# A two-layer graph network on eight cores: the last block's sums in even banks, the final norm by pieces, biases as stored rows, squares shared between two engines

## The chip, the cores and the metric

The kernel runs on all 8 NeuronCores of one Trainium2 chip. Each core owns 1250 of the 10000 nodes and computes its rows of the output from inputs in HBM; the cores exchange nothing. The metric is the device time of the slowest core in microseconds. Each core has TensorE (PE; its weight loads are shown apart as PEld), VectorE (DVE), ScalarE (ACT), GpSimd (POOL) and SyncE (SP). They run their own instruction lists and wait for each other on semaphores. Transfers are done by 16 DMA engines for each core and are issued by SP, POOL and ACT.

## What is computed

`x` and `item_feat` are 10000 x 128, `adj` is 10000 x 10000 (400 MB), all float32.

```python
# first layer
h = item_feat @ W_item.T + b_item
b = x @ W_user.T + b_user
x1 = layernorm(x + relu(adj @ h + b))
# second layer: the weights are a function of each entry of adj
msg = x1 @ W + B
w = where(adj < 1, exp(-(1/adj - 1)**2 / 0.5), 0)
out = layernorm(x1 + w @ msg)
```

Each core needs `x1` of all nodes, since every message goes to every row, and it computes all of it. So it reads the whole of `adj` once for the first layer, and its own 1250 columns of the transposed matrix serve both layers.

## The kernel before

**Tiles and blocks.** The nodes are numbered so that a core's own 1250 come last. Rows of the transposed `adj` (the nodes that are summed over) are cut in 79 tiles of 128 (a few are shorter: one of 46, one of 98). Columns (the nodes whose sum is built) are cut in eight blocks of 1024, a ninth, last block of 558, and the own columns. A *unit* is what one transfer brings into one of 7 `raw` buffers: two tiles of a wide block (128 x 2048), three tiles of the last block (128 x 1674), or one tile of the own columns (128 x 1250). There are 427 units, numbered in the order of their work; the last block holds numbers 391 to 426, of which 8 are own units.

**The work on a unit.** float32 is split in two parts that PE multiplies at full rate. ACT copies `raw` to `high` (L664, 3 buffers), DVE subtracts, `low = raw - high` (L827), and PE makes three passes over the unit: `high` with `feat_high` (L879), `high` with `feat_low` (L883), `low` with `feat_high` (L888). In a pass PE makes one matmul for each tile and each PSUM bank, and each loads its weights anew. A wide block adds up in two banks of 512 columns (`stream`). The last block's 558 columns add up in the same two banks, 384 in the first and 174 in the second, since the first three of its five tiles of nodes have 384 and the other two 128 + 46. The own columns add up in banks of 512, 512 and 226 (`first_own`, `both_own`). ACT may write `high` of unit x only when PE is done with unit x - 3, SP may load unit x when PE is done with x - 7.

**The second layer's weights.** For each of 79 tiles, w of 1250 columns is computed in place: DVE masks (L822), ACT takes the logarithm (L657) and exp(-log) (L653), the reciprocal. Then comes the square: either on ACT (L649, `(w - 1)^2`, then exp in L641) or on DVE (L811, `(w - 2) * w`, then exp with another bias in L644). Before, the uses read together with their own unit (`direct`, `early`) alternate between both, while the ten late ones (`reread`: tiles 69 to 73 and 64 to 68, loaded a second time by POOL) have the square on DVE. An *apply* (L923) multiplies a tile's messages by its weights in float32: 512, 512 and 226 columns, added up in `second_own` and half of `both_own`.

**The order.** `Plan.place_stages` lists for each unit x which stages each engine does beside it; each engine walks x from 0 to the end and runs the stages of x in a fixed order of the code. So the order within each engine is fixed when the kernel is built. Near the end of the last block stand the own rows' norm and messages (L708 to L803), then, behind unit 426: the sums of the last block (ACT L612, DVE L740), an apply, the turn into rows (L935), the products (L946), five applies of weights stored earlier, and the last five applies (tiles 64 to 68), whose weights are finished by ACT and DVE meanwhile.

**The tail.** When all 79 applies are done (`applied` = 79), ACT and DVE copy the sums out of three banks, PE turns them into ten tiles of rows (L976), DVE takes statistics of all ten (L708, L713, L716), ACT logarithm and exp (L672, L674), DVE one Newton step (L720 to L726) and the normalising (L839), and SP stores in four transfers (L541).

**The start.** SP's queue holds in this order: `w_item`, the first items, `b_item`, the first unit, items, units. Both biases are stored as 128 numbers and spread to 128 partitions by a transfer that reads the same 512 bytes for each; `b_msg` is issued by ACT at unit 2 behind `w_user` and `w_msg`.

## Time and profile before

| | |
|---|---|
| median of 3 runs | 1384.16 us (1381.18 to 1390.26) |
| the profiled execution | 1378.6 us |
| its span on the slowest core (4) | 1376.6 us |
| spans of the eight cores | 1368.2 to 1376.6 us |
| PE busy | 1328.8 us, 97% |
| DVE busy | 1148.6 us, 83% |
| ACT busy | 1066.0 us, 77% |
| read from HBM | 421 MB, 309 GB/s over the span |

The profile is one execution on the slowest core. Busy times are of instructions; a matmul's end is modelled, so starts are the better ruler for PE. "PEclk" is the share of full clock that PE was granted. In a timeline a row may merge several instructions of one kind (x6), and "[1.93 <-DVE low L827]" says that the engine stood idle 1.93 us before and that DVE's `low` ended it.

### The profile page before, as it was taken

The numbers are of one execution on the slowest core, as the hardware profiler recorded it, in microseconds if no ns is written. First come the engines' busy times: TensorE is split into PE (matmuls) and PEld (weight loads), VectorE is DVE, ScalarE is ACT, GpSimd is POOL, SyncE is SP. The second block draws the span as 40 slices with busy tenths as digits, with TensorE's granted clock in tenths as the row PEclk, the third lists the DMA queues.
The fourth block names the chain that finished last, engine by engine and source line by source line (L and its number), as shares of the span: only waits on it lengthen the run. The fifth ranks groups of instructions, "written<-read, shape, count | busy, mean of one in ns | idle before, by whom it ended". The sixth has DMA issues, their size and how long they took to land.

```text
span 1376.6 us, 14894 instructions; the slowest of 8 cores (1368.2 to 1376.6 us)
## 1 busy us (share of the span) xinstructions
PE 1328.8 (97%) x5920; PEld 1045.6 (76%) x5920; DVE 1148.6 (83%) x994; ACT 1066.0 (77%) x782; POOL 23.3 (2%) x49
## 2 busy tenths in 40 slices
PE   6899989999999999999999999999999999999996
PEld 5667777777877777777777777778777777788883
DVE  4778889888888899888988898889888988888974
ACT  3656777887878888888878888888788888889852
POOL 1000000000000000000000000000000000000000
PEclk9999999999999999999999999999999999999998
DMA  9999999999999999999989999999989999878840
GB/s 251 329 318 338 321 334 322 326 305 332 330 320 319 325 347 318 345 320 341 335 313 312 344 330 333 328 332 337 329 298 323 339 334 335 297 262 287 295 149 19
DMA packets 68869, 425.87 MB, mean 309 GB/s; under 512 B 7918, under 2 KB 9808, under 8 KB 28864
## 3 DMA queue, kind: packets, MB, share of 16 engines
q1 hardware_dynamic: 63440, 406.07, 87.5%
q0 software_dynamic: 4784, 18.66, 4.4%
q8 instruction: 47, 0.77, 0.2%
q10 hardware_dynamic: 576, 0.20, 0.2%
q14 instruction: 22, 0.18, 0.0%
HBM read 421.05 MB, written 3.84 MB: 309 GB/s over the span
## 4 chain that ended last, share of the span: by engine, by line
PE 84%; DMA 8%; DVE 4%; ACT 2%; issue 1%; SPq 0%; DVEq 0%; ACTq 0%
PE stream L879 20%; PE stream L888 20%; PE stream L883 20%; PE second_own L923 10%; DMA raw<-adj 8%; PE first_own L888 3%; PE first_own L879 3%; PE first_own L883 2%; PE both_own L923 2%; DVE low L827 2%; ACT high L664 1%; PE spare L946 1%; PE stream L902 1%; PE both_own L888 1%; PE both_own L883 1%
## 5 line engine op out<-in xcount | busy, mean ns | idle before, releaser
L827 DVE TENSOR_TENSOR low<-raw,high 128x2048 fp32r<-128x2048 f32 (+2 forms) x427 | 884.2, 2082 | 186.3 <-ACT high L664 185.2
L664 ACT ACTIVATE high<-raw 128x2048 fp32r<-128x2048 f32 (+2 forms) x427 | 742.8, 1744 | 248.7 <-PE stream L888 168.7
L879 PE MATMUL stream<-high,feat_high 128*128 128x512 f32 (+4 forms) x1422 | 390.0, 397 | 19.5 <-ACT high L664 12.3
L888 PE MATMUL stream<-low,feat_high 128*128 128x512 f32 (+4 forms) x1422 | 371.0, 384 | 6.5 <-DVE low L827 6.4
L883 PE MATMUL stream<-high,feat_low 128*128 128x512 f32 (+4 forms) x1422 | 369.2, 382 | 0.0
L879 PEld LDWEIGHTS stream<-high,feat_high 128*128 128x128 f32 (+2 forms) x1422 | 257.0, 190 | 75.3 <-ACT high L664 21.0
L888 PEld LDWEIGHTS stream<-low,feat_high 128*128 128x128 f32 (+2 forms) x1422 | 259.5, 189 | 65.7 <-DVE low L827 16.2
L883 PEld LDWEIGHTS stream<-high,feat_low 128*128 128x128 f32 (+2 forms) x1422 | 261.8, 189 | 52.2
L923 PE MATMUL second_own<-weights,msg 128*128 128x512 f32 x256 | 120.8, 594 | 0.0
L822 DVE SCALAR_TENSOR_TENSOR weights<-raw 128x1250 f32<-128x1250 f32 x66 | 95.9, 1453 | 0.0
L657 ACT ACTIVATE weights<-weights 128x1250 f32<-128x1250 f32 x69 | 85.2, 1235 | 2.3 <-DVE weights L822 2.1
L653 ACT ACTIVATE weights<-weights 128x1250 f32<-128x1250 f32 x69 | 85.1, 1233 | 0.0
L923 PEld LDWEIGHTS second_own<-weights,msg 128*128 128x128 f32 x256 | 45.4, 189 | 34.0 <-issue 30.8
L888 PE MATMUL first_own<-low,feat_high 128*128 128x512 f32 (+2 forms) x158 | 50.5, 401 | 5.5 <-DVE low L827 5.4
L811 DVE SCALAR_TENSOR_TENSOR weights<-weights 128x1250 f32<-128x1250 f32 x36 | 52.3, 1453 | 0.9 <-ACT weights L653 0.9
L879 PE MATMUL first_own<-high,feat_high 128*128 128x512 f32 (+2 forms) x158 | 52.9, 416 | 0.0
L883 PE MATMUL first_own<-high,feat_low 128*128 128x512 f32 (+2 forms) x158 | 50.0, 398 | 0.0
L923 PEld LDWEIGHTS both_own<-weights,msg 128*128 128x128 f32 x128 | 24.3, 190 | 30.6 <-issue 30.6
L644 ACT ACTIVATE weights<-weights 128x1250 f32<-128x1250 f32 x36 | 44.5, 1236 | 0.9 <-DVE weights L811 0.9
L641 ACT ACTIVATE weights<-weights 128x1250 f32<-128x1250 f32 x33 | 40.7, 1234 | 0.0
L649 ACT ACTIVATE weights<-weights 128x1250 f32<-128x1250 f32 x33 | 40.7, 1232 | 0.0
L923 PE MATMUL both_own<-weights,msg 128*128 128x226 f32 x128 | 34.9, 354 | 0.0
(134 smaller groups left out, 626.5 us busy)
## 6 DMA issues: line engine op xcount, KB each, us to landing
raw<-adj SPq DMA_DIRECT2D x312, 1024.0 KB, 9.4
raw<-adj SPq DMA_DIRECT2D x78, 625.0 KB, 8.5
raw<-adj SPq DMA_DIRECT2D x25, 837.0 KB, 6.9
x_blk<-x_t POOLq DMA_DIRECT2D x8, 512.0 KB, 10.6
over<-adj POOLq DMA_DIRECT2D x6, 625.0 KB, 11.1
early_weights<-weights POOLq DMA_DIRECT2D x5, 625.0 KB, 10.7
raw<-early_weights SPq DMA_DIRECT2D x5, 625.0 KB, 3.9
y<-item_t POOLq DMA_DIRECT2D x10, 256.0 KB, 8.9
```

The lines of the kernel that those rows point to most:

```text
L641: nc.scalar.activation(w, w, ACT.Exp, scale=-2.0).then_inc(weighted, 1)
L644: nc.scalar.activation(w, w, ACT.Exp, bias=-2.0, scale=-2.0).then_inc(weighted, 1)
L653: nc.scalar.activation(w, w, ACT.Exp, scale=-1.0).then_inc(inverted, 1)
L657: nc.scalar.activation(w, w, ACT.Ln, bias=TINY).then_inc(logged, 1)
L664: nc.scalar.activation(high[x % HALVES][0:rows, 0:cols], raw[x % RAW][0:rows, 0:cols], ACT.Copy).then_inc(high_ready, 1)
L811: nc.vector.scalar_tensor_tensor(w, w, 2.0, w, ALU.subtract, ALU.mult).then_inc(dve_squared, 1)
L822: nc.vector.scalar_tensor_tensor(w, r, 1.0, r, ALU.is_lt, ALU.mult).then_inc(masked, 1)
L827: nc.vector.tensor_tensor(low[x % RAW][0:rows, 0:cols], raw[x % RAW][0:rows, 0:cols], f32(high[x % HALVES][0:rows, 0:cols]), ALU.subtract) ...
L879: nc.tensor.matmul(acc, feat_high[0:TILE[t], t, :], move_high[0:TILE[t], i * wide_all + at:i * wide_all + at + wide], start=starts and i = ...
L883: nc.tensor.matmul(acc, feat_low[0:TILE[t], t, :], move_high[0:TILE[t], i * wide_all + at:i * wide_all + at + wide], start=False, stop=Fal ...
L888: last = nc.tensor.matmul(acc, feat_high[0:TILE[t], t, :], move_low[0:TILE[t], i * wide_all + at:i * wide_all + at + wide], start=False, s ...
L923: last = nc.tensor.matmul(sums_own(2, j), message(t), w[0:TILE[t], at:at + wide], start=i == 0 and j < 2, stop=i == TILES - 1, skip_group_ ...
```

## The change

1. **Banks.** The last block's 558 columns add up in 280 and 278 columns instead of 384 and 174. The turn, statistics, product and messages still go by three and two tiles of nodes, which now straddle the banks, so the turn waits for both sums.
2. **Squares.** Of the ten late uses of weights, the odd ones that start more than four units before the end (uses 69, 71, 73 and 75) have their square on ACT instead of DVE.
3. **Tail.** The last five applies go bank by bank instead of tile by tile. When a bank is complete, ACT copies it, PE turns it between applies of the next, and statistics, scale, normalising and store go by these three pieces (4, 4 and 2 tiles). Piece 1 is normalised by ACT (`w * rstd + shift`, with the shift computed by one more DVE operation).
4. **Biases.** `b_item` and `b_msg` are stored as 128 equal rows of 512 bytes, and each partition reads its own.

```diff
+        self.BANKS = []
+        for wide in self.WIDTH:
+            first = BANK if wide == self.WIDE else (wide + 2) // 4 * 2
+            self.BANKS.append([(0, first), (first, wide - first)])
...
+        self.BY_PART = self.applied_in[-(self.FIRST_OWN - self.FIRST_LAST):]
...
-        self.act_squares = [kind != "reread" and u % 2 == 1 for u, (kind, _, _) in enumerate(self.uses)]
+        self.act_squares = [x < end_x - 4 and u % 2 == 1 for u, (_, _, x) in enumerate(self.uses)]
...
-            return [(stream[j][:, 0:wide], at, wide) for _, j, at, wide, _ in pl.chunks[2 * b:2 * b + 2]]
+            return [(stream[j][:, 0:wide], at, wide) for j, (at, wide) in enumerate(pl.BANKS[b])]
...
-            sync.dma_start(b_item_bc[:], b_item.rearrange("(a d) -> a d", a=1).to_broadcast([P, D])).then_inc(b_item_loaded, 16)
+            sync.dma_start(b_item_bc[:], b_item).then_inc(b_item_loaded, 16)
...
-                    act.dma_start(b_msg_bc[:], b_msg.rearrange("(a d) -> a d", a=1).to_broadcast([P, D])).then_inc(consts_loaded, 16)
+                    act.dma_start(b_msg_bc[:], b_msg).then_inc(consts_loaded, 16)
...
-            act.wait_ge(applied, TILES)
+            def out_copy(j):
+                at, wide, _ = pl.OWN_PARTS[j]
+                act.wait_ge(part_summed[j], 1)
+                nc.scalar.activation(z_t[:, at:at + wide], sums_own(2, j), ACT.Copy).then_inc(z_copied[j], 1)
...
             act.wait_ge(own_product, 1)
...
+            out_copy(0)
+            out_rstd0(0)
+            out_copy(1)
+            out_copy(2)
+            out_rstd0(1)
+            act.wait_ge(out_shift_ready, 1)
+            for p, i, _, _, rows in own_tiles_of(1):
+                last = nc.scalar.activation(res[0:rows, p, :], out_bank[1][0:rows, i * D:(i + 1) * D], ACT.Identity,
+                                            bias=n_shift[0:rows, p:p + 1], scale=n_rstd[1][0:rows, p:p + 1])
+            last.then_inc(out_ready[1], 1)
+            out_rstd0(2)
...
                 for t in pl.stage("apply", x):
+                    if t in pl.BY_PART:
+                        continue
...
-                    pe.wait_ge(y_ready, n + 1)
+                    pe.wait_ge(y_ready, 2 * BLOCKS if n >= CHUNKS - 2 else n + 1)
...
+            def apply_part(tiles, j):
+                at, wide, _ = pl.OWN_PARTS[j]
+                for t in tiles:
+                    pe.wait_ge(msg_ready, made_by[t])
+                    pe.wait_ge(weighted, use_of[t] + 1)
+                    ends = t == pl.BY_PART[-1]
+                    last = nc.tensor.matmul(sums_own(2, j), message(t), weights_of(use_of[t])[0:TILE[t], at:at + wide],
+                                            start=False, stop=ends, skip_group_check=True)
+                    if ends:
+                        last.then_inc(part_summed[j], 1)
...
+            apply_part(pl.BY_PART, 0)
+            apply_part(pl.BY_PART[:2], 1)
+            out_turn(0)
+            apply_part(pl.BY_PART[2:], 1)
+            apply_part(pl.BY_PART[:3], 2)
+            out_turn(1)
+            apply_part(pl.BY_PART[3:], 2)
+            out_turn(2)
```

On DVE each of the three pieces does what the norm did before for all ten tiles: statistics, aggregates, variance, four operations of the Newton step, and (pieces 0 and 2) the normalising.

**The order of instructions.** First DVE ahead of the `low` of unit 417, in the last block (`low_53`: the number names a buffer; `over_20_60` is a place in memory where one tile's weights stand). Before:

```order
L794 TENSOR_SCALAR x_own<-spare,n_meanvar,n_rstd 128x128 [waits n_rstd_ready]
L794 TENSOR_SCALAR x_own<-spare,n_meanvar,n_rstd 128x128 x3
L794 TENSOR_SCALAR x_own<-first_own,n_meanvar,n_rstd 128x128 x5
L794 TENSOR_SCALAR x_own<-first_own,n_meanvar,n_rstd 98x128
L811 SCALAR_TENSOR_TENSOR over_20_60<-over_20_60 128x1250 [waits inverted]
L827 TENSOR_TENSOR low_53<-raw,high 128x1674 [waits high_ready]
```

Now:

```order
L833 TENSOR_SCALAR x_own<-spare,n_meanvar,n_rstd 128x128 [waits n_rstd_ready]
L833 TENSOR_SCALAR x_own<-spare,n_meanvar,n_rstd 128x128 x3
L833 TENSOR_SCALAR x_own<-first_own,n_meanvar,n_rstd 128x128 x5
L833 TENSOR_SCALAR x_own<-first_own,n_meanvar,n_rstd 98x128
L866 TENSOR_TENSOR low_53<-raw,high 128x1674 [waits high_ready]
L861 SCALAR_TENSOR_TENSOR over_0_56<-over_0_56 128x1250 [waits weights_loaded73]
```

The square (L811) is gone from this place; `low` follows the own rows' normalising.

The same place on ACT, from the exp of the weights ahead on. Before:

```order
L644 ACTIVATE weights<-weights 128x1250 [waits dve_squared]
L653 ACTIVATE over_20_60<-over_20_60 128x1250 [waits logged]
L664 ACTIVATE high<-raw 128x1674 [waits multiplied,raw_loaded4]
L657 ACTIVATE over_20_61<-over_20_61 128x1250 [waits masked]
L664 ACTIVATE high<-raw 128x1674 [waits multiplied,raw_loaded5]
L644 ACTIVATE over_20_60<-over_20_60 128x1250 [waits dve_squared]
```

Now:

```order
L667 ACTIVATE weights<-weights 128x1250 [waits dve_squared]
L676 ACTIVATE over_20_60<-over_20_60 128x1250 [waits logged]
L687 ACTIVATE high<-raw 128x1674 [waits multiplied,raw_loaded4]
L672 ACTIVATE over_20_60<-over_20_60 128x1250 [waits inverted]
L680 ACTIVATE over_20_61<-over_20_61 128x1250 [waits masked]
L687 ACTIVATE high<-raw 128x1674 [waits multiplied,raw_loaded5]
L664 ACTIVATE over_20_60<-over_20_60 128x1250 [waits act_squared]
```

One square (L672) has come in between two `high` copies (L664 before, L687 now), and the exp of these weights (L664 now, L644 before) waits for ACT's own square instead of DVE's. Uses 69, 73 and 75 have the same change.

Second the tail on PE, from the last two of the last five applies on. Before:

```order
L923 MATMUL second_own<-over_10_58,msg 128x512 x2
L923 MATMUL both_own<-over_10_58,msg 128x226
L923 MATMUL second_own<-over_30_62,msg 128x512 x2
L923 MATMUL both_own<-over_30_62,msg 128x226
L976 MATMUL first_own<-ident,y 128x128
L976 MATMUL first_own<-ident,y 98x128
L976 MATMUL stream<-ident,y 128x128 x8
```

Now, the last five applies whole:

```order
L1038 MATMUL second_own<-weights,msg 128x512 x2
L1038 MATMUL second_own<-over_0_57,msg 128x512
L1038 MATMUL second_own<-over_10_58,msg 128x512
L1038 MATMUL second_own<-over_30_62,msg 128x512
L1038 MATMUL second_own<-weights,msg 128x512 x2
L1046 MATMUL stream<-ident,y 128x128 x4
L1038 MATMUL second_own<-over_0_57,msg 128x512
L1038 MATMUL second_own<-over_10_58,msg 128x512
L1038 MATMUL second_own<-over_30_62,msg 128x512
L1038 MATMUL both_own<-weights,msg 128x226 x2
L1038 MATMUL both_own<-over_0_57,msg 128x226
L1046 MATMUL stream<-ident,y 128x128 x4
```

Before, three matmuls belong to one tile; now the first bank is complete after five matmuls, and the turns of the first two pieces (L1046) stand between applies of later banks.

## Rows read from the trace of the kernel before

**Rows 1.** The cores: span, mean granted clock.

```profile
core 3: 1368.2 us, clock 0.990
...
core 4: 1376.6 us, clock 0.991
```

**Rows 2.** Stretches of core 4: length, busy of each engine (instructions), clock, DMA share, GB/s.

```profile
0.00:10.00 10.00, 2.05 (x8) 1.78 (x8) 1.11 (x6) 1.91 (x2) 1.53 (x8) 1.00 0.80 111
200.00:250.00 50.00, 47.60 (x205) 36.99 (x204) 45.00 (x47) 41.67 (x33) 0.54 (x1) 0.97 0.99 327
250.00:1208.00 958.00, 956.35 (x4151) 752.52 (x4149) 827.37 (x625) 784.94 (x555) 4.77 (x9) 1.00 0.96 326
1208.00:1340.00 132.00, 127.26 (x714) 109.01 (x715) 112.66 (x146) 108.00 (x96) 5.76 (x11) 0.97 0.75 252
```

**Rows 3.** The same view of core 3, its first 10 us.

```profile
0.00:10.00 10.00, 2.05 (x8) 1.78 (x8) 1.55 (x6) 1.99 (x3) 1.53 (x8) 1.00 0.67 181
```

**Rows 4.** DMA issues: queue, kind, count, size, us from issue to landing.

```profile
w_item_sb<-w_item_t SPq DMA_DIRECT2D x1, 64.0 KB, 1.9
b_item_bc<-b_item SPq DMA_DIRECT2D x1, 64.0 KB, 6.6
...
b_msg_bc<-b_msg ACTq DMA_DIRECT2D x1, 64.0 KB, 19.0
```

**Rows 5.** PE timeline, passes: start, us, line, operation (first shape named), records.

```profile
1198.85 1.07 PE L879 MATMUL stream<-high,feat_high 128*128 128x512 f32 x4
1199.75 1.07 PE L883 MATMUL stream<-high,feat_low 128*128 128x512 f32 x4
...
1268.59 0.64 PE L883 MATMUL first_own<-high,feat_low 128*128 128x512 f32 x2
...
1269.17 0.63 PE L888 MATMUL first_own<-low,feat_high 128*128 128x512 f32 x2
...
1270.59 1.03 PE L883 MATMUL stream<-high,feat_low 128*128 128x384 f32 x6
1271.45 1.03 PE L888 MATMUL stream<-low,feat_high 128*128 128x384 f32 x6
```

**Rows 6.** The same timeline: PE's two halts in the last block.

```profile
1230.66 0.84 PE L888 MATMUL first_own<-low,feat_high 128*128 128x512 f32 x2 [1.93 <-DVE low L827]
...
1302.12 1.34 PE L888 MATMUL stream<-low,feat_high 128*128 128x384 f32 x6 [1.95 <-DVE low L827]
```

**Rows 7.** Timelines of ACT (first two rows) and DVE in the last block.

```profile
1260.96 1.25 ACT L664 ACTIVATE high<-raw 128x1250 fp32r<-128x1250 f32 x1 [2.01 <-PE stream L888]
...
1338.17 0.88 ACT L612 ACTIVATE x_blk<-stream,b_user_col 128x384 f32<-128x384 f32 x2 [9.51 <-PE stream L888]
...
1278.42 1.46 DVE L811 SCALAR_TENSOR_TENSOR over<-over 128x1250 f32<-128x1250 f32 x1
...
1298.82 1.44 DVE L811 SCALAR_TENSOR_TENSOR over<-over 128x1250 f32<-128x1250 f32 x1
1300.18 1.89 DVE L827 TENSOR_TENSOR low<-raw,high 128x1674 fp32r<-128x1674 f32 x1
```

**Rows 8.** Timeline of the last applies and the tail, all engines.

```profile
1352.57 1.88 PE L923 MATMUL second_own<-weights,msg 128*128 128x512 f32 x4
...
1354.20 1.25 ACT L644 ACTIVATE over<-over 48x1250 f32<-48x1250 f32 x1 [1.52 <-DVE over L811]
...
1354.67 1.88 PE L923 MATMUL second_own<-weights,msg 128*128 128x512 f32 x4
...
1363.46 0.36 ACT L670 ACTIVATE y<-both_own 128x226 f32<-128x226 f32 x1 [8.02 <-PE both_own L923]
...
1366.37 1.68 DVE L708 BATCH_NORM_STATS2 n_stats<-stream 128x6 f32<-128x128 f32 x8 [2.21 <-PE stream L976]
...
1369.28 0.17 DVE L716 TENSOR_SCALAR n_var<-n_meanvar 128x10 f32<-128x10 f32 x1
...
1370.80 2.64 DVE L839 TENSOR_SCALAR raw<-stream,n_meanvar,n_rstd 128x128 f32<-128x128 f32 x8
```

87 lines of the change are left out of this document (59 added, 28 removed).

## The prediction

> **What bounds the kernel now.** Start with the cores [rows 1]: all eight run nearly alike, the slowest (core 4) 8.4 us longer than the fastest (core 3), and all are granted 0.99 of the full clock. So one core's story serves, and the slowest core sets the time. Next come the stretches of core 4 [rows 2]. From 250 to 1208 us PE is busy 956.35 of 958 us; nothing of the change lies there. What it touches is the ends. In the first 10 us the DMA engines are 0.80 busy yet move only 111 GB/s, where later stretches show 327; up to about 250 us they are 0.99 busy and PE has gaps (2.4 us of the last 50), and the chain of waits runs through transfers of `raw`. There the DMA bounds. In the last block (1208 to 1340 us) PE idles 4.7 of 132 us. After that come a few applies and the final norm.
>
> **The biases.** Both of the page's bias loads move 64 KB, like `w_item`, but they read one row 128 times [rows 4]. `w_item` lands in 1.9 us; `b_item`, next but one in the same queue, takes 6.6; `b_msg` 19.0, behind two others in its own queue. On core 3, whose broadcast went better, the first 10 us moved 181 GB/s [rows 3], 0.70 MB more than core 4 [rows 2]; at 327 GB/s that is 2.1 us of a DMA that bounds until 250 us. The first load of `raw` is queued right behind `b_item`. With 128 stored rows I expect `b_item` near the landing of `w_item`, so even core 3 gains about 1 us and core 4 about 2.1 + 1 = 3 us. Since the slowest core then is another that gains less, I take **2.5 us**. Bounds: 0 if the row count is not the cause, and 4.7 (6.6 minus 1.9, all of it moved to `raw`) at the top.
>
> **The banks.** One pass over a three-tile unit of the last block is six matmuls, 384 and 174 columns in turn, 3 x 558 = 1674 columns. Passes follow each other in 0.86 us (1270.59 to 1271.45 in [rows 5]). In the wide blocks four matmuls of 512 columns take 0.90 us (1198.85 to 1199.75 in [rows 5]), 0.225 to 0.226 each, of which 512 columns at 2.4 GHz are 0.213: 13 ns stay per matmul. By that price six matmuls of 280 and 278 would take 0.698 + 6 x 0.013 = 0.776 us. The difference is 0.085 us per pass. Why the short one costs more: 0.86 / 3 = 0.287 for a pair, less 0.173 for the 384, leaves 0.114 for 174 columns, which want only 0.086. A pass over an own unit (512, 512, 226) takes 0.58 (1268.59 to 1269.17 in [rows 5]); less 2 x 0.226 that leaves 0.128 for 226, which want 0.107. So a matmul seems never shorter than some 0.114 to 0.128 us, the time in which the next weights come in; 278 columns want 0.129 and lie just above. The last block has 79 tiles, three passes each, 79 three-tile passes in sum: 79 x 0.085 = **6.7 us of PE work**. Ends: 0 if the floor is a fixed cost of each matmul, 6.7 if the columns rule.
>
> The Trainium skill ("TensorE: Matmul & The Clock Gate", section LDWEIGHTS) puts a weight load at its columns over 1.2 GHz, 107 ns for 128; by it the short matmul would lose 21 ns, and the sum would be 237 x 0.021 = 5.0 us, an estimate. The trace shows 28 ns lost.
>
> **What of that reaches the end.** PE is not always what comes last. It stands idle for DVE's `low` of an own unit before 1230.66 (1.93 us) and of a stream unit before 1302.12 (1.95 us) [rows 6], and behind each halt matmuls run at 1.2 GHz for a while: two of an own unit take 0.84 us behind the first, 0.63 elsewhere [rows 5, 6]. The granted clock of the whole stretch is 0.97 [rows 2], 0.03 x 132 = 4 us of full clock gone, some 2 us a halt. A faster PE only waits longer there. Ahead of the first halt lie five three-tile units (15 passes, 1.3 us); DVE and ACT, which get a buffer when PE is done with it, come at most two units' gain earlier. I take 0.4 of the 1.3.
>
> Between the halts lie 14 more units, 3.6 us of PE work. The second halt ends when DVE gets to `low` at 1300.18, which stands right behind a square of the weights at 1298.82 [rows 7]. Here the shared squares count: two of the four that move stood on DVE ahead of that place, at 1278.42 and 1298.82 [rows 7]. The second removes 1300.18 - 1298.82 = 1.4 us of the wait directly. The rest of DVE's row ahead hangs on ACT: ACT waited 2.01 us for PE before 1260.96 [rows 7] and its timeline then shows no gap up to the own norm; with PE 0.4 + 5 x 0.255 = 1.7 us earlier that start moves by 1.7, but the first square, now on ACT ahead of the later `high` copies, takes 1.2 of it (an operation of 1250 elements, 1.25 at most [rows 8]). So 1.4 + 0.5 = **1.9 us** at 1302. PE reaches that wait 0.4 + 3.6 = 4.0 us earlier, so the halt gets longer (about 4 us), and the clock falls behind it as now.
>
> From 1302 to the end of the block: one pass of the halted unit, six three-tile units and four single tiles, 23 passes, 2.0 us. At the third unit behind the halt DVE comes last once more, and the third square, gone from behind that unit's `low`, gives most of it back. I take **1.8**. Block: 1.9 + 1.8 = **3.7 us**. ACT has room for its four added squares: it waits 9.51 us for the block's end before 1338.17 [rows 7]. Ends: 0 if the banks bring nothing and the squares cancel; 7 if the halts shrink too.
>
> The one added wait, both sums before the first turn, is hidden: an apply of 2.1 us stands on PE between the block's end and the turn. SP's and POOL's instructions stay in their order; no other edit moves anything ahead of the tail.
>
> **The tail.** Let T be the start of the first of the last five applies, 1352.57 [rows 8]. Now: an apply takes 2.10 us (the next starts 1354.67), the last ends at 1363.4 = T + 10.9, copy and transposes until 1366.37, statistics 2.91 for ten tiles (to 1369.28), variance to scale 1.52 (to 1370.80), normalising 0.33 a tile (2.64 for 8), then about 2.5 us of stores until 1376.6: T + 24.0.
> After: of the 2.10 us for 1250 columns, 512 columns take 0.86 and 226 take 0.38, in proportion. Part 0 is summed at T + 4.3, plus 0.2 to drain; ACT copies in 0.6 (between the 0.36 of 226 columns [rows 8] and twice that), while PE does two more, to T + 6.0; four transposes, 0.5, and DVE starts at T + 6.6. Its piece: 4 x 0.29 + 1.52 + 4 x 0.33 = 4.0, T + 10.6. PE goes on: 3 x 0.86 + 3 x 0.38 to T + 10.2, transposes of part 1 to T + 10.8, two more and those of part 2 to T + 12.5. DVE's piece 1 is scaled at T + 10.8 + 1.16 + 1.52 + 0.2 (the added shift) = T + 13.7; ACT normalises four tiles at 0.28 each (between 0.21 for a tiny operation and 0.36), T + 14.8, with piece 2's logarithm queued behind it; DVE's statistics of piece 2 are hidden there. Then 1.3 + 2 x 0.33 = T + 16.8, and stores 2.5: T + 19.3. Gain 4.7; I take **4.6**. PE needs the last tile's weights 5 us sooner, at T + 3.4 = 1356.0; they are ready at 1354.20 + 1.25 = 1355.45 [rows 8], both hanging on the block's end, so 0.5 us of cover remains. Ends: 2.5 if a wait of 2 us opens there, 5.5 if ACT and DVE overlap better.
>
> **Sum:** 2.5 + 3.7 + 4.6 = 10.8 us, 11 from 1378.6 of the profiled execution, that is 1367.6. That execution lies 5.6 below the median of 1384.16, so the same 11 from the median: **1373 us**.
>
> **Rivals.**
> A, the forecast: chance 0.50, own range 1368 to 1378.
> B, the bank gain comes through whole, since DVE and ACT get their buffers earlier than I reckon and one halt shrinks (some 2 us with its clock): 2.5 + 6.7 + 4.6 = 13.8, 1370. For it: ACT waits for PE at 1260.96. Against: both halts are DVE's. 0.18.
> C, no gain from the banks: each matmul has a floor by itself, or columns alone set the time. Then the block gives about 1.4 + 0.4 from the squares: 8.9 us, 1375. Against: [rows 5]. 0.10. The Trainium skill ("TensorE: Matmul & The Clock Gate", section on the back-to-back issue gap) has columns over 2.4 GHz plus 2.5 ns, 237.5 ns for either split; by that rule case C holds. The trace disagrees, with 287 ns for the pair.
> D, the slow broadcast is the eight cores' rush on the memory and not the one row: no gain at the start, 8.3 us, 1376. For it: core 3 had it fast with the same row. 0.14.
> E, the last tile's weights come late for the pieces: by 4 us, since ACT and DVE make them after the block in one row: 7 us, 1377. 0.05.
> F, slower: ACT's four squares. ACT runs without a gap from 1260.96 to 1289. If its lead over PE were gone, each square would stop PE for 1.14 us and cost some 1.9 more by the clock: 4 x 3.1 = 12.4 lost, the bank gain swallowed; with 2.5 and 4.6 gained, 5.3 slower, 1389. It decides once ACT's `high` lands later than PE's last pass of the unit before. 0.03.
>
> **Numbers.** The range 1365 to 1380 takes in A to E, the bounds of the start (0 to 4.7) and the spread of the runs. A measurement of this kernel can tell about 1% (13.8 us) from no change. Faster by more than that needs B or a start worth 5: 0.28. Within 1%: 0.69. Slower: 0.03.
>
> **What would show it.** Start: `b_item` landing near 2 us, over 180 GB/s in the first 10 us on every core, the first `high` copy before 10 us. Banks: passes of 0.78 us. Halts: PE idle before the own unit near 2.8 us and before the stream unit near 4 us; `low` there 2 us earlier beyond the start's gain. Squares: ten weights' squares after the direct ones, four on ACT. Tail: 19.3 us from T to the end of the span. Wrong it would be above all if PE's halts changed by more than 1 us, or the start moved nothing.

## The result, and the profile after

The changed kernel took **1378.0 us** (median of 19 runs, 1374.6 to 1407.5), the kernel before, timed beside it, 1383.5 (19 runs, 1379.3 to 1390.3). The ratio is 0.9959, with a 95% interval of 0.9942 to 0.9976: 5.7 us faster (3.3 to 8.0), inside the 1% that the prediction called no change. The forecast was 11 us. The time lies in the predicted range, 5 us above its number. Three of the 19 runs (1395.4 us and above) were in a slower state of the chip and are left out of the ratio.

Timed again on two chips (2 and 3 in the table below), beside the kernel before at 1378.9 on both, the same kernel took 1368.4 and 1368.6 us: 0.9930 (0.9917 to 0.9944) and 0.9918 (0.9885 to 0.9950). There the forecast of 11 us was met to within a microsecond (10.5 and 10.3 between the medians). So two questions are open after the result: where did 5 us stay in the first measurement, and did the terms of the sum hold one by one?

In the profiled execution of the changed kernel core 3 is the slowest. The cores stand closer together than before [rows 1], and the first 10 us move 173 to 186 GB/s on all eight, where four of them moved 111 to 123 before [rows 2]. The fences show the spans; the stretches of core 3 (length, busy time of PE, PEld, DVE, ACT and POOL with instructions, clock, DMA share, GB/s); and the landings of the small loads.

```profile
core 1: 1368.8 us, clock 0.993
...
core 3: 1373.4 us, clock 0.989
```

```profile
0.00:10.00 10.00, 2.05 (x8) 1.78 (x8) 1.55 (x6) 1.91 (x2) 1.53 (x8) 1.00 0.76 176
...
10.00:250.00 240.00, 219.03 (x968) 170.66 (x969) 188.85 (x153) 159.57 (x115) 11.27 (x21) 0.96 1.00 320
...
250.00:1208.00 958.00, 955.54 (x4138) 749.55 (x4137) 824.87 (x623) 785.22 (x553) 4.77 (x9) 1.00 0.99 326
1208.00:1340.00 132.00, 124.24 (x723) 105.13 (x722) 110.71 (x144) 113.25 (x102) 5.76 (x11) 0.96 0.81 259
```

```profile
w_item_sb<-w_item_t SPq DMA_DIRECT2D x1, 64.0 KB, 2.0
b_item_bc<-b_item SPq DMA_DIRECT2D x1, 64.0 KB, 4.1
b_msg_bc<-b_msg ACTq DMA_DIRECT2D x1, 64.0 KB, 16.8
```

**Where the profiled execution lost 5 us.** The row from 10 to 250 us tells it: the DMA engines are busy all the time and move 320 GB/s; on the other seven cores it is 320 to 322. In the profile of the same kernel on the second chip this stretch of the slowest core reads:

```profile
10.00:250.00 240.00, 218.92 (x975) 169.11 (x976) 191.35 (x154) 161.47 (x116) 11.27 (x21) 0.99 1.00 326
```

There the eight cores move 325 to 330 GB/s. The DMA bounds this stretch, so 321 instead of 327 in 240 us is some 4.5 us. The first `high` of the last block (unit 391) starts at 1203.9 us in the mean of the cores, against 1198.6 in the profile before and 1197.9 on the second chip; from there to the end the changed kernel takes the same time in both, 167.1 and 167.5 us. So what this execution lost lies ahead of everything that the change touches but the first 10 us, in the rate at which the memory delivered. Why it delivered less there is not settled.

This explains the profile, not the ratio. Between the first measurement and the other two the medians differ by 9.6 us for the changed kernel (1378.0 and 1368.4), but also by 4.6 for the kernel before (1383.5 and 1378.9). Slowness that strikes both drops out of the ratio; the profile of the kernel before shown here, at 327 GB/s and 1378.6 us, is of an execution that had none of it. Why the changed kernel lost 5 us more than the kernel before is not shown by any run. One trace of it is on record: in the 16 runs of the ratio the cores lie 8.8 us apart in the mean (standard error 1.2), against 5.2 and 5.0 on chips 2 and 3, so in this measurement the cores were not drawn together as they were there.

The last block in the changed kernel, PE's timeline (core 3; columns as in [rows 5, 6]):

```profile
1233.41 1.22 PE L946 MATMUL first_own<-low,feat_high 128*128 128x512 f32 x2 [2.71 <-DVE low L866]
...
1274.58 0.93 PE L937 MATMUL stream<-high,feat_high 128*128 128x280 f32 x6
1275.36 0.94 PE L941 MATMUL stream<-high,feat_low 128*128 128x280 f32 x6
...
1298.40 1.04 PE L946 MATMUL stream<-low,feat_high 128*128 128x280 f32 x6
1299.48 1.04 PE L937 MATMUL stream<-high,feat_high 128*128 128x280 f32 x6
...
1304.22 1.56 PE L946 MATMUL stream<-low,feat_high 128*128 128x280 f32 x6 [2.93 <-DVE low L866]
...
1316.36 1.05 PE L946 MATMUL stream<-low,feat_high 128*128 128x280 f32 x6 [1.09 <-DVE low L866]
```

A pass now follows the last in 1275.36 - 1274.58 = 0.78 us, as predicted. The halts of [rows 6] have grown from 1.93 and 1.95 us to 2.71 and 2.93, and a third one has opened, which lasted 0.3 us before (the kernels with all squares on DVE have one more, of 0.4 to 0.5 us, a unit later). A table of the halts on all eight cores, read from their timelines (us of idle time before the pass with `low`):

| kernel | own unit (first) | unit 417 (second) | third |
|---|---|---|---|
| before | 1.91 to 1.94 | 1.95 to 1.96 | 0.26 to 0.32 |
| changed | 2.67 to 2.71 | 2.91 to 2.93 | 1.01 to 2.63 (seven cores) |
| banks alone | 2.67 to 2.71 | 3.71 to 3.74 | 1.04 and 2.63 on two cores, on the others none |

The tail of the changed kernel, all engines:

```profile
1352.95 1.88 PE L1038 MATMUL second_own<-weights,msg 128*128 128x512 f32 x4
...
1354.61 1.25 ACT L667 ACTIVATE over<-over 48x1250 f32<-48x1250 f32 x1 [1.52 <-DVE over L850]
...
1357.70 0.60 ACT L692 ACTIVATE y<-second_own 128x512 f32<-128x512 f32 x1 [1.84 <-PE second_own L1038]
1359.35 0.60 PE L1046 MATMUL stream<-ident,y 128*128 128x128 f32 x4
...
1359.99 0.89 DVE L875 BATCH_NORM_STATS2 n_stats<-stream 128x6 f32<-128x128 f32 x4 [5.41 <-PE stream L1046]
...
1364.54 0.89 DVE L875 BATCH_NORM_STATS2 n_stats<-stream 128x6 f32<-128x128 f32 x4 [0.37 <-PE stream L1046]
...
1367.55 1.51 ACT L709 ACTIVATE raw<-stream,n_shift,n_rstd 128x128 f32<-128x128 f32 x4 [1.03 <-DVE n_shift L893]
...
1368.94 0.21 ACT L697 ACTIVATE n_log<-n_var 128x2 f32<-128x2 f32 x1
...
1370.22 0.73 DVE L897 TENSOR_SCALAR raw<-first_own,n_meanvar,n_rstd 128x128 f32<-128x128 f32 x2
```

With T = 1352.95 the span ends at T + 20.5 instead of T + 24.0 [rows 8].

### The profile page after: what moved, and what is told of

The parts are those of the page before. It is cut to its first block, busy times and chain, and to the rows that moved or that the text cites. A ratio compares the mean times of both kernels' runs of the same rounds, so it can differ in the third digit from the quotient of the medians.

```text
span 1373.4 us, 14917 instructions; the slowest of 8 cores (1368.8 to 1373.4 us)
## 1 busy us (share of the span) xinstructions
PE 1326.8 (97%) x5920; PEld 1040.9 (76%) x5920; DVE 1144.0 (83%) x996; ACT 1074.8 (78%) x795; POOL 23.3 (2%) x49
## 4 chain that ended last, share of the span: by engine, by line
PE 78%; DMA 11%; DVE 5%; ACT 4%; issue 2%; SPq 0%; DVEq 0%; ACTq 0%
PE stream L937 19%; PE stream L946 18%; PE stream L941 18%; DMA raw<-adj 11%; PE second_own L983 8%; PE first_own L946 2%; DVE low L866 2%; PE first_own L937 2%; ACT high L687 2%; PE first_own L941 2%; PE both_own L983 2%; PE spare L1006 1%; PE stream L960 1%; PE second_own L1038 1%; DVE weights L861 1%
## 5 line engine op out<-in xcount | busy, mean ns | idle before, releaser
L687 ACT ACTIVATE high<-raw 128x2048 fp32r<-128x2048 f32 (+2 forms) x427 | 743.0, 1745 | 248.7 <-DMA raw<-adj 146.5
L983 PE MATMUL second_own<-weights,msg 128*128 128x512 f32 x248 | 116.9, 594 | 0.0
L664 ACT ACTIVATE weights<-weights 128x1250 f32<-128x1250 f32 x34 | 42.0, 1234 | 0.0
L672 ACT ACTIVATE weights<-weights 128x1250 f32<-128x1250 f32 x34 | 41.9, 1233 | 0.0
L946 PEld LDWEIGHTS first_own<-low,feat_high 128*128 128x128 f32 (+2 forms) x158 | 23.9, 191 | 13.4 <-DVE low L866 10.2
## 6 DMA issues: line engine op xcount, KB each, us to landing
x_blk<-x_t POOLq DMA_DIRECT2D x8, 512.0 KB, 10.8
```

What stands on the lines that cost most here:

```text
L664: nc.scalar.activation(w, w, ACT.Exp, scale=-2.0).then_inc(weighted, 1)
L687: nc.scalar.activation(high[x % HALVES][0:rows, 0:cols], raw[x % RAW][0:rows, 0:cols], ACT.Copy).then_inc(high_ready, 1)
L946: last = nc.tensor.matmul(acc, feat_high[0:TILE[t], t, :], move_low[0:TILE[t], i * wide_all + at:i * wide_all + at + wide], start=False, s ...
L983: last = nc.tensor.matmul(sums_own(2, j), message(t), w[0:TILE[t], at:at + wide], start=i == 0 and j < 2, stop=i == TILES - 1, skip_group_ ...
```

## The experiments

To tell the parts apart the span is cut at instructions that every version has: the first `high` of the last block (unit 391), the `low` of the unit behind the second halt (417), and ACT's copy of the block's sums (x_blk). "Block" is from unit 391's `high` to the sums, "tail" from the sums to the end of the span. Means over the eight cores, one profile each; the times and ratios are of the timed runs. The five profiles that share the old block have it at 135.3 to 136.0, so smaller differences between blocks need the cores one by one.

| kernel (chip) | time, us | ratio to before | unit 391, mean (last) | block | tail |
|---|---|---|---|---|---|
| before (profile shown) | | | 1198.6 (1201.8) | 135.6 | 38.2 |
| changed (profile shown) | 1378.0 | 0.9959 | 1203.9 (1205.5) | 132.3 | 34.8 |
| rows alone (1) | 1375.7 | 0.9973 | 1197.9 (1200.0) | 135.3 | 38.2 |
| all but rows (1) | 1372.3 | 0.9951 | 1199.6 (1203.4) | 132.6 | 34.8 |
| tail alone (1) | 1375.7 | 0.9977 | 1199.9 (1202.8) | 135.8 | 34.8 |
| banks alone (1) | 1376.5 | 0.9982 | 1199.5 (1203.2) | 133.1 | 37.6 |
| changed (2) | 1368.4 | 0.9930 | 1197.9 (1200.8) | 132.7 | 34.8 |
| all but rows (2) | 1372.1 | 0.9955 | 1199.0 (1202.7) | 132.5 | 34.8 |
| rows alone (2) | 1375.4 | 0.9976 | 1197.3 (1199.6) | 135.6 | 38.1 |
| changed, squares as before (2) | 1369.3 | 0.9931 | 1196.9 (1199.6) | 133.1 | 34.8 |
| changed (3) | 1368.6 | 0.9918 | 1197.0 (1199.7) | 132.9 | 34.8 |
| changed, two more edits (3) | 1366.7 | 0.9899 | 1197.1 (1199.7) | 131.5 | 34.3 |
| stored rows, first one read (3) | 1376.7 | 0.9974 | 1196.7 (1201.4) | 136.0 | 38.0 |
| banks of 332 and 226 alone (3) | 1376.1 | 0.9974 | 1197.8 (1203.5) | 133.7 | 37.6 |

The kernel before took 1379.0, 1378.9 and 1378.9 us on chips 1, 2 and 3.

### Each part by itself

**The rows alone**, the kernel before with

```diff
-            sync.dma_start(b_item_bc[:], b_item.rearrange("(a d) -> a d", a=1).to_broadcast([P, D])).then_inc(b_item_loaded, 16)
+            sync.dma_start(b_item_bc[:], b_item).then_inc(b_item_loaded, 16)
```

and the same for `b_msg`.

> The kernel before with the two biases stored as 128 rows and nothing else. Theory S (the stored rows let transfers run faster and so disturb the DMA-bound first 250 us and the well-filled middle no more than before; the slower middle in the profile after was chance): the first high copy near 10 us on every core, the last block's first high copy within 1 us of the kernel before on the mean of the cores, total 0 to 3 us less. Theory R (all eight cores now start in step and read the same addresses range at the same time, or HBM serves them worse): first high copy near 10 us too, but the last block begins 3 to 5 us later than before on the mean of the cores, total 1 to 4 us more. The last block and the tail take the times of the kernel before (136 and 38.4 us).

Measured: 3.3 us between the medians, ratio 0.9973 (0.9963 to 0.9984), and unit 391 at 1197.9: as S says, not R.

**All but the rows**, the changed kernel with that edit undone.

> The changed kernel with the biases read from one row again. Last block and tail as in the changed kernel (132.3 and 34.8 us on the mean of the cores). Theory S: total 0 to 3 us above the changed kernel, ratio to before 0.995 to 0.998. Theory R: total 2 to 4 us below the changed kernel, ratio 0.992 to 0.994, and the last block begins near 1199 us (mean of the cores), not 1204.

Measured: 6.7 us, ratio 0.9951 (0.9938 to 0.9963). The ratio is S's, but the time is 5.7 us below the changed kernel's in the first measurement and unit 391 starts at 1199.6, as R says. So this run, set against another measurement, does not decide between them.

**The tail alone**, the kernel before with the third part of the change.

> The kernel before with the last five applies and the final norm by pieces alone (banks 384 and 174, late squares on DVE, biases from one row). From the last block's sums to the end: 34.8 us as in the changed kernel, 3.6 less than before, if the pieces alone make it; ratio 0.997. If the evener banks or the squares had a part in it (the weights of the last tiles come from ACT and DVE), it lies between 35.5 and 38.

Measured: 3.3 us, ratio 0.9977 (0.9966 to 0.9987). The tail takes 34.8 us, so the pieces alone make it.

**The banks alone**, the kernel before with the table `BANKS`, its uses and the wait for both sums.

> The kernel before with banks of 280 and 278 alone. Passes over three-tile units of 0.78 us. Theory of the prediction (both halts in the last block are DVE's and eat the gain, the squares give 1.4 us of it back): the block takes 136 less about 2 us, with PE idle longer before the own unit and before unit 417. Rival (the banks alone bring what the changed kernel shows, the squares nothing): 3.3 us less. Tail 38.4 us. Ratio 0.998.

Measured: 2.6 us, ratio 0.9982 (0.9973 to 0.9991). The block is 2.5 us shorter, with longer halts, nearer to the theory's 2 than to the rival's 3.3.

The tail's and the banks' gains make 5.9 us; with the squares it is 6.7. The rows on top of that would be 10. On this chip the parts promised about what the prediction had summed, and the whole had brought 5.7 in the measurement of the result.

### Do the parts add up?

**The changed kernel again**, unedited, on a chip where its parts are timed too.

> The changed kernel itself, beside the same kernel without the stored bias rows and the kernel before with the rows alone, all on one chip. On the chip of the first four experiments the rows alone brought 3.7 us (0.9973) and everything but the rows 6.8 us (0.9951), 10.5 in sum, while the changed kernel, on another chip, brought 5.7 (0.9959) and reached the last block 3 to 5 us late. Theory S (the two chips, or chance, made that difference; the parts add up): ratio to before 0.9915 to 0.9940, 1.0 to 4.0 us below the kernel without the rows, start of unit 391's high at 1197 to 1200 us in the mean of the cores. Rival R (the rows help alone, but together with the rest, or in general, they cost the stretch before the last block what they gave at the start): within 1 us of the kernel without the rows or above it, unit 391's high at 1200 us or later, both with the same block (132.3 to 132.6 us) and tail (34.8 us).

> The changed kernel with the biases loaded as before (one row read 128 times), again, for the comparison with the whole change on one chip. Both theories: block 132.6 us and tail 34.8 us (they hang on nothing of the memory), ratio to before 0.994 to 0.997. Theory S: 1.0 to 4.0 us slower than the whole change. Rival R: within 1 us of the whole change, or faster than it.

> The kernel before with the stored bias rows alone, again. It tells whether the 3.7 us of its first run (2.2 to 5.1 by the interval) hold. Theory S: ratio 0.996 to 0.9985, that is 2 to 5.5 us; first high between 9.7 and 10.6 us on all cores, where before half the cores start at 11.8 or later. Rival R: ratio above 0.9985; the early starts are lost again by unit 391, whose high starts within 1 us of before in the mean.

Measured: the whole change 1368.4 us, without the rows 1372.1, the rows alone 1375.4, before 1378.9. The rows bring 3.5 us by themselves and 3.7 on top of the rest, and unit 391 starts at 1197.9; theory S holds and R falls. On the third chip the whole change brings 10.3 us again.

What the rows change is best seen in the timed runs' spans of all cores. The mean over the cores falls from 1373.6 to 1370.8 (chip 1) and from 1373.2 to 1371.4 (chip 2), 1.8 to 2.8 us. The distance from the fastest core to the slowest falls from 7.8 and 7.7 us (standard error 0.4 and 0.7) to 6.1 and 5.1 (0.6 and 0.4). Without the rows some cores start their first `high` at 9.6 to 11.3 us and others at 11.7 to 12.9, with the rows all at 9.6 to 10.6. The slowest core sets the time, so it gains both. The landing of `b_item` is split in the same way: with one row read 128 times 4.8 to 6.0 us on the early cores and 6.3 to 7.3 on the late ones, with own rows 3.7 to 5.0 on all.

### Is it the storing or the reading?

**Stored rows, first one read**: the kernel before with both biases stored 128 times, as in the change, and

```diff
-            sync.dma_start(b_item_bc[:], b_item.rearrange("(a d) -> a d", a=1).to_broadcast([P, D])).then_inc(b_item_loaded, 16)
+            sync.dma_start(b_item_bc[:], b_item[0:1, :].to_broadcast([P, D])).then_inc(b_item_loaded, 16)
```

> The kernel before with both biases stored as 128 rows, of which each partition still reads the first: the tensors are those of the change, the transfers those of before. Theory V (what is slow is that eight cores ask 128 times each for the same 512 bytes): ratio 0.999 to 1.001, b_item lands in 6 us or more, and on some cores the first high stays at 11.5 us or later. Rival W (it was where the small tensors lay in memory, which the longer tensors change): ratio 0.9965 to 0.9985, like the stored rows read each by its own partition; first high by 10.7 us on every core.

Measured: 2.2 us between the medians, ratio 0.9974 (0.9951 to 0.9997), nearer to W's band than to V's, with an interval that reaches into both. But the load itself behaves as V says on some cores. The landing of `b_item` on the slowest core of this kernel:

```profile
b_item_bc<-b_item SPq DMA_DIRECT2D x1, 64.0 KB, 7.3
```

and in the kernel whose partitions read their own rows (second run of the rows alone):

```profile
b_item_bc<-b_item SPq DMA_DIRECT2D x1, 64.0 KB, 4.0
```

The two cores on which it takes 7.1 and 7.3 us make their first `high` at 12.5 and 12.8 us (on the other six it takes 4.9 to 5.5), and the distance from the fastest to the slowest core stays at 9.0 us (standard error 0.6). So the slow, uneven load is the reading of one row 128 times, and reading own rows is what draws the cores together. The mean over the cores is 2.6 us lower all the same (1370.4 against 1373.0), with the transfers as before. So how much of the 3.3 to 3.7 us comes from the reading and how much from the storing is open. Where the tensors lie once these are longer would be one reason, but no run tests it.

### How wide must a bank be?

**Banks of 332 and 226 columns**, the banks alone with

```diff
-            first = BANK if wide == self.WIDE else (wide + 2) // 4 * 2
+            first = BANK if wide == self.WIDE else 332
```

> The kernel before with banks of 332 and 226 columns in the last block (280 and 278 in the change, 384 and 174 before), nothing else changed. Theory K (a matmul takes its columns plus 13 ns, but not less than the time of the next weight load, read as 0.114 to 0.128 us): 332 columns take 0.138 + 0.013 = 0.151, 226 take 0.128 as in the own passes, or 0.107 where the floor is 0.107; a pass of three tiles 0.80 to 0.84 us, block 134.0 to 135.0 us, ratio 0.9985 to 0.9995. Rival L (only an even split helps, or the cost follows how uneven the banks are in another way): in proportion to the wider bank's excess, 0.82 to 0.84. Rival M (any second bank above 174 columns is as good as 278): 0.78 us a pass and a block of 133.1, as with 280 and 278. The starts of successive passes decide it.

PE's timeline of this kernel (core 4):

```profile
1281.77 0.96 PE L890 MATMUL stream<-high,feat_low 128*128 128x332 f32 x6
1282.56 0.96 PE L895 MATMUL stream<-low,feat_high 128*128 128x332 f32 x6
1283.35 1.89 PE L930 MATMUL second_own<-weights,msg 128*128 128x512 f32 x4
```

Measured: successive passes 0.79 to 0.80 us apart, 0.265 for a pair. With 0.138 + 0.013 for 332 columns, 226 columns take 0.114, just what 174 columns took before (0.114, by [rows 5]). So in this stream the short matmul sits on a floor of 0.114 us for both widths (both by subtraction; the same subtraction gives 0.12 for 226 columns in the own units, where a pass of 512, 512 and 226 takes 0.576 in the median); 280 and 278 (0.259 the pair) are both above it. Theory K holds, at the low end of its band, and L and M fall, though 226 comes within 0.02 us a pass of the best. The time itself (0.9974, 0.9950 to 0.9998) does not tell 332 from 280.

### What are the squares worth?

**The changed kernel with all ten late squares on DVE**:

```diff
-        self.act_squares = [x < end_x - 4 and u % 2 == 1 for u, (_, _, x) in enumerate(self.uses)]
+        self.act_squares = [kind != "reread" and u % 2 == 1 for u, (kind, _, _) in enumerate(self.uses)]
```

> The changed kernel with all ten late squares on DVE, as before. The prediction gave the shared squares 1.9 us at the halt before unit 417 (1.4 of the removed square on DVE, 0.5 of ACT's row) and part of 1.8 behind it. With the banks alone on the first chip, the stretch from unit 398's low to unit 417's took 37.10 us against 36.61 with the squares, and from there to the sums 97 us less than with them by 0.55. Theory Q (the squares bring only what these two differences show): block 0.7 to 1.3 us longer than the whole change (133.1 to 133.6), ratio to before 0.5 to 1.5 us worse, hardly to be told in the time. Rival P (the prediction's step holds, the square removed ahead of low is worth 1.4): block 1.9 us longer or more. Rival N (the squares bring nothing; ACT's own square delays high by as much as DVE saves): block within 0.4 us.

Measured: 0.9 us slower than the whole change on the same chip (1369.3 and 1368.4, not told apart), block 0.5 us longer (133.1 and 132.7). Theory P falls: the squares together are not worth 1.9 at unit 417's `low`. (P is not what the prediction says; see below. And the 37.10 and 36.61 us of the expectation are the stretch from 417's `low` to the sums.) The block lies between Q's band (0.7 to 1.3 longer) and N's (0.4). The difference up to that `low` is 0.2 us, on cores of equal clock too. Why, stands in two engines' rows of the changed kernel (core 3, ACT and then DVE):

```profile
1282.60 1.23 ACT L672 ACTIVATE over<-over 128x1250 f32<-128x1250 f32 x1
...
1284.87 1.59 ACT L687 ACTIVATE high<-raw 128x1674 fp32r<-128x1674 f32 x1
...
1297.84 1.59 ACT L687 ACTIVATE high<-raw 128x1674 fp32r<-128x1674 f32 x1
```

```profile
1281.60 1.90 DVE L866 TENSOR_TENSOR low<-raw,high 128x1674 fp32r<-128x1674 f32 x1 [0.60 <-ACT high L687]
...
1286.50 1.90 DVE L866 TENSOR_TENSOR low<-raw,high 128x1674 fp32r<-128x1674 f32 x1 [1.62 <-ACT high L687]
...
1300.37 1.99 DVE L833 TENSOR_SCALAR x_own<-first_own,n_meanvar,n_rstd 128x128 f32<-128x128 f32 x6
1302.27 1.90 DVE L866 TENSOR_TENSOR low<-raw,high 128x1674 fp32r<-128x1674 f32 x1
...
1314.40 3.14 DVE L866 TENSOR_TENSOR low<-raw,high 128x1674 fp32r<-128x1674 f32 x2
```

ACT's square of use 69 (1282.60) puts its next `high` 1.1 us later than with the banks alone, and DVE, which has lost that square, stands idle 0.60 + 1.62 us for ACT; the statistics of the own rows, and all that hangs on them up to 1302.27, come 1.1 us later. The square of use 71, gone from between 1300.37 and 1302.27, gives 1.4 back. Behind unit 417 the squares bring 0.8 us on the five cores whose clock fell behind the second halt (37.04 to 36.23 from that `low` to the sums) and cost 0.7 on the three that kept it, by the third halt (see below). With all squares on DVE the same row has no idle time for a `high`, but the square stands ahead of `low` again (core 4):

```profile
1287.53 1.99 DVE L833 TENSOR_SCALAR x_own<-first_own,n_meanvar,n_rstd 128x128 f32<-128x128 f32 x6
1289.44 1.45 DVE L850 SCALAR_TENSOR_TENSOR over<-over 128x1250 f32<-128x1250 f32 x1
1290.81 1.89 DVE L866 TENSOR_TENSOR low<-raw,high 128x1674 fp32r<-128x1674 f32 x1
```

### A version that is faster than both

If that reading is right, only the square of use 71 should move, and use 69's should stay on DVE. And the tail's rows show the last logarithm at 1368.94, behind four normalisings of 1.51 us on ACT, though its variance had been ready since 1368.4 (L882, which starts at 1368.24 and takes 0.17). **The changed kernel with two more edits**:

```diff
-        self.act_squares = [x < end_x - 4 and u % 2 == 1 for u, (_, _, x) in enumerate(self.uses)]
+        self.act_squares = [x < end_x - 4 and u % 2 == 1 and u != 69 for u, (_, _, x) in enumerate(self.uses)]
...
                                             bias=n_shift[0:rows, p:p + 1], scale=n_rstd[1][0:rows, p:p + 1])
+                if i == 1:
+                    out_rstd0(2)
             last.then_inc(out_ready[1], 1)
-            out_rstd0(2)
```

> The changed kernel with two edits: use 69's square back on DVE (71, 73 and 75 stay on ACT), and in the tail the last piece's logarithm and exp are done by ACT after two of piece 1's four normalisings instead of behind all four. Theory G (use 69's square on ACT delays ACT's high, and by it DVE's statistics of the own rows, by 1.1 us, while DVE had room for it; only the square of use 71, right ahead of unit 417's low, is worth moving): the stretch from unit 398's low to unit 417's takes 67.9 us instead of 69.0, ACT waits for nothing longer than before ahead of 417, and the halt shrinks by as much; the whole block 131.6 us instead of 132.7, if the gain goes through. Rival H (DVE's row ahead of unit 417 takes the square's 1.4 us itself, it has no room): 69.0 to 69.3 us, block as in the whole change or longer. Tail: the last logarithm starts when its variance is ready, 0.5 us sooner, 34.3 us instead of 34.77 from the block's sums to the end; rival: 34.8, if the stores of piece 1 set the end. Ratio to before 0.9915 to 0.9925 if both hold; 1.6 us below the whole change.

> The changed kernel on this chip too, for comparison with the version that has two more edits. Both theories: block 132.7 us, tail 34.8 us, as before. By the second chip its ratio to before is 0.9930; where its profile was of another chip, 0.9959. If the parts add up on any chip: 0.9915 to 0.9945.

Measured: 1366.7 us, against 1368.6 for the change and 1378.9 for the kernel before on the same chip, 12.2 between the medians; its ratio to before is 0.9899 (0.9858 to 0.9940). The runs of the two versions do not overlap (1366.1 to 1367.9, and 1368.1 to 1372.0). The stretch from unit 398's `low` to unit 417's falls from 69.05 to 68.00 us (by 1.1 on cores of equal clock) and the second halt from 2.9 to 2.4 on every core, as theory G said, the tail from 34.8 to 34.3. Its PE at the second halt, and ACT in the tail (core 7):

```profile
1295.84 1.05 PE L947 MATMUL stream<-low,feat_high 128*128 128x280 f32 x6 [2.38 <-DVE low L867]
```

```profile
1360.64 0.81 ACT L709 ACTIVATE raw<-stream,n_shift,n_rstd 128x128 f32<-128x128 f32 x2 [1.02 <-DVE n_shift L894]
1361.53 0.20 ACT L697 ACTIVATE n_log<-n_var 128x2 f32<-128x2 f32 x1
...
1361.88 0.79 ACT L709 ACTIVATE raw<-stream,n_shift,n_rstd 128x128 f32<-128x128 f32 x2
```

## Why the prediction came out as it did

**The sum.** Predicted 10.8 = 2.5 + 3.7 + 4.6. On chips 2 and 3 the change brought 10.5 and 10.3; by parts the rows 3.3 to 3.7, the block 2.7 to 3.3, the tail 3.4. So the total was right there because two terms that were too large met one that was too small; that it came within 1 us is in part luck. In the measurement of the result it was 5.7. The changed kernel's profile there is 5 us late by the memory's rate between 10 and 250 us, which no step of the prediction had; why that measurement took more from the changed kernel than from the kernel before is open. Case B falls, since the banks brought 2.5 and not 6.7.

**The start** was mis-sized and one of its reasons was wrong. `b_item` landed at 4.1 us, not near 2; the first 10 us moved 173 to 186 GB/s, not over 180 on every core; the first `high` came at 9.8 to 10.6 us on the eight cores, before 10 on two. "The slowest core then is another that gains less" went the wrong way: the cores that had started late were the last to end, and the spread itself shrank. 2.5 was predicted, 3.3 to 3.7 measured, of which part may belong to the storing. Case D falls as far as the load goes: the same eight cores, starting together, had it in 3.7 to 5.0 us with own rows.

**The passes** took 0.78 us, and the work saved (6.7 us) rests on that. Case C falls. The Trainium skill ("TensorE: Matmul & The Clock Gate", section LDWEIGHTS) puts a weight load of 128 columns at 107 ns, an estimate of the floor that is 7 ns under the 0.114 us measured for 174 and for 226 columns.

**What reached the end.** At the first halt 0.4 was predicted and 0.44 measured (from unit 391's `high` to unit 398's `low`, 27.32 and 26.88 us). At the second the 1.9 came out as 1.75 up to 417's `low` (0.44 + 70.31 - 69.00), and by the steps given. The prediction had 1.7 from the banks (ACT's row starts that much earlier) and 0.2 from the squares (1.4 for the removed one, less 1.2 for the added one). The banks alone bring 1.6 and the squares 0.2; the added square costs 1.1, the removed one gives 1.4. The path is the one named: ACT's `high` of unit 409, which waited 2.01 us for PE before [rows 7], now waits 1.04 (core 3).

```profile
1263.75 1.25 ACT L687 ACTIVATE high<-raw 128x1250 fp32r<-128x1250 f32 x1 [1.04 <-PE stream L946]
```

The second halt was to be about 4 us. With the banks alone it is 3.7, so the reckoning of PE's side was near. (A halt 2 us longer would also have counted among the prediction's own signs of being wrong, which allowed 1 us; the two do not fit each other.) In the changed kernel it is 2.9. `low` comes 0.3 earlier there, and PE has to wait already ahead of it: ACT's `high` of unit 417 starts at 1297.84 and takes 1.59, and PE's first pass on it starts at 1299.48, while the pass before, at 1298.40, was to take 0.78. That is case F's condition, met at this one unit by 0.3 us, in front of a wait for `low` that would have held PE anyway; so it cost nothing. The two make 0.6 of the 0.8 us between these kernels; the rest is in small waits just ahead of that pass.

**What the clock did.** The prediction took the clock's fall behind each halt as given. Behind the first halt it differs from core to core. Six three-tile passes behind it start within 5.8 us on four cores before and within 7.4 on the other four; in the changed kernel 5.5 us on three, 7.0 on four and 8.3 on core 3. The granted clock of the 9 us behind the halt is 1.00 where the passes are quickest, 0.81 on the next group and 0.65 on core 3. PE's loss there is not all taken out of its waiting: ACT's `high` waits for PE's buffers, so 417's `low` moves with it, and the halt in front of it lasts the same on all cores, to 0.02 us. From 398's `low` to 417's, us:

| kernel | clock 1.00 | clock 0.81 | clock 0.65 |
|---|---|---|---|
| before | 69.58 (4 cores) | 71.04 (4) | |
| changed | 68.41 (3) | 69.10 (4) | 70.37 (1) |
| banks alone | 68.63 (2) | 69.34 (6) | |
| changed, all squares on DVE | 68.62 (1) | 69.33 (6; one more at 0.84: 69.14) | |

At equal clock the change is worth 1.2 or 1.9 us here; the 1.3 of the means is what different mixes of cores left of it. The squares' 0.2 stands in both columns.

"The clock falls behind it as now", said of the second halt, was true on seven of the eight cores (0.66 to 0.82; before, 0.81 on all). Core 5 kept its full clock, and it did not pay. Stretches of core 5 and core 0 behind their second halts, then core 5's third halt:

```profile
1302.23:1311.23 9.00, 8.99 (x72) 9.00 (x73) 9.00 (x15) 9.00 (x9) 0.00 (x0) 1.00 0.98 294
```

```profile
1300.77:1309.77 9.00, 9.00 (x59) 9.00 (x60) 9.00 (x15) 9.00 (x9) 0.00 (x0) 0.81 0.98 279
```

```profile
1314.37 1.76 PE L946 MATMUL stream<-low,feat_high 128*128 128x280 f32 x6 [2.63 <-DVE low L866]
```

DVE's `low` there comes 12.1 us behind 417's on both, so core 5 stands 2.63 us for it and core 0 1.04. Behind the longer halt the clock falls (0.82 in the next 9 us, 1.00 on core 0), where PE is what comes last, and core 5's sums come 37.66 us behind 417's `low`, those of the other seven 36.24 to 36.30.

Behind 417 1.8 was predicted and 1.6 measured (38.00 and 36.43; 1.2 and 1.0 in the other two profiles, where three and four cores kept their clock as core 5 did). Up to the third halt's `low` DVE has a row without a gap, 1302.27 to 1314.40 now and 1300.18 to 1312.32 before: 12.13 and 12.14 us. A faster PE can only wait there, and it does, in the third halt. Behind it the banks alone bring 0.9 (37.10), and the rest comes from the square of use 73, which no longer stands between two `low` (the last DVE row above holds two).

So in this block PE's 6.7 us of saved work brought 2.5 (banks alone, 135.6 to 133.1), since DVE sets its end in three places.

**The tail**: 4.6 predicted, 3.4 measured; mechanism right, size off. The chain ran T + 4.75 (copy, predicted 4.5), 7.0 (statistics, 6.6), 11.6 (second piece, 10.8), 14.6 (ACT's normalising, 13.7), 16.0 (last logarithm, 14.8), 18.0 (last normalising ends, 16.8), 20.5 (end, 19.3). Of the 1.2 us missed 0.8 are PE's turns between applies and the copy's start, 0.3 ACT's four normalisings (1.39 us from the first to the next operation, 0.35 each, where 0.28 was assumed between 0.21 and 0.36). The banks shorten the old tail by 0.6 us, and most of that is the clock on some cores: PE's last eight transposes before took 1.97 us at half speed on the core shown, and 1.09 with the banks alone. Before (core 4), and the banks alone (core 4):

```profile
1364.36 1.97 PE L976 MATMUL stream<-ident,y 128*128 128x128 f32 x8
```

```profile
1359.54 1.09 PE L983 MATMUL stream<-ident,y 128*128 128x128 f32 x8
```

Case E did not occur: the last tile's weights were ready at 1355.9, and the pieces did not wait for them. Case F did not either; but its mechanism, an added square that delays `high`, took back 1.1 of the 1.4 us that the removed square gave, by way of DVE.

## What to carry to other kernels

Work saved on one engine reaches the end only at the places where that engine comes last, or through another engine that waits for it, as ACT did here for PE's buffers; a list of its halts, before and after, tells at once how much of the saving turned into waiting. Before an operation is moved from one engine to another, look at who waits for the receiving engine's next result, and move the one that stands right ahead of the critical instruction, not its neighbours. Where cores differ in the clock behind a halt, compare cores of equal clock: a mean over the cores mixes the change with how many of them lost it. Where the slowest core sets the time, something that makes the cores start alike is worth more than its mean gain.

## What the runs showed of the hardware

- A matmul in this stream with its own 128-column weight load took no less than 0.114 us: the same for 174 and for 226 columns in the last block (0.12 for 226 in the own units). From 278 columns on, it took its columns at 2.4 GHz and 13 ns.
- A load of 64 KB by 128 reads of one 512-byte row, by eight cores at once, landed in 4.8 to 7.3 us, unevenly over the cores, and in 3.7 to 5.0 us with a row of its own for each partition. With the former some cores began 1 to 3 us late, and the distance between the fastest and the slowest core at the end was 7.7 to 9.0 us instead of 4.9 to 6.1 (but 8.8 in the first measurement, with own rows too).
- Behind the same halt, in the same execution, some cores went on at full speed and others made their next one to three passes at 1.2 GHz (1.54 us a pass instead of 0.78; granted clock 1.00, 0.81 or 0.65 in the 9 us behind it), after 1.9 us of idle time as after 2.7. A core that kept its full clock behind one halt stood longer in the next (2.6 us instead of 1.0 to 1.3), lost its clock behind that one and, in the changed kernel, ended the block 1.4 to 1.5 us later.
- The stretch that the memory bounds ran at 320 to 322 GB/s on all eight cores in one measurement and at 325 to 330 in the others, for the same kernel. That is 5 us, as much as the change's best part. The kernel before took 4.6 us more in that measurement as well. A change of this size is best timed on more than one chip.
